# Where two products of a fused attention and gated-FFN kernel stand: both halves of down around the numerator, gate from the low part first, queries in two other banks

### Which function is being tuned?

```python
qkv = relu(einsum('bnc,oc->bno', x, qkv_weight)).reshape(B, N, 3, 32, 8)
q, k, v = ...
v_pad = concatenate([v, ones])
vk   = einsum('bnhe,bnhd->bhed', v_pad, k)
vk_q = einsum('bhed,bnhd->bnhe', vk, q)
y = (vk_q[..., :8] / (vk_q[..., 8:] + 1e-15)).reshape(B, N, 256) @ proj.T + proj_bias
x1 = layernorm(x + y)
h  = silu(x1 @ wg.T) * (x1 @ wu.T)          # 768 hidden, int weights / 127
out = layernorm(x1 + h @ wd.T)
```

### Which lines change?

The products stay the same and so does their number. In a turn, down's float16 products of the second half (`down_top(i - 1, 1, ...)`) now stand ahead of the queries, next to those of the first half, and its float32 ones behind them. Gate and up begin with the low part of x1 where the block's number j is even. Queries go to up 0 and gate 0, and their second half waits until VectorE has read vk out of gate 0; VectorE reads it ahead of `att_of`. ScalarE does a half of x1's top and then a half of the queries' relu, twice, where it did both relus and then both tops. VectorE does both halves of down ahead of `xT_lo_of`.

```diff
-        q_ps, vk_ps = (up_ps[1][:], up_ps[0][:]), gate_ps[0][:]
+        q_ps, vk_ps = (up_ps[0][:], gate_ps[0][:]), gate_ps[0][:]
# ScalarE, attention_step
-                q_relu(i + 2, q_ps)
                 if not any_i and i == 1:
                     act.wait_ge(x1T_whole_ok, 1)
-                x1T_top_spread(i, i)
+                for k in range(KC):
+                    x1T_top_spread(i, i, (k,))
+                    q_relu(i + 2, q_ps, halves=(k,))
# VectorE, made_ahead
                 rden_of(i + 1)
+                vk_of(i + 2, vk_ps)
                 att_of(i + 1)
-                vk_of(i + 2, vk_ps)
                 att_blocks(i + 1)
                 x1T_lo_spread(i)
                 down_blocks(i - 1, 0)
+                down_blocks(i - 1, 1)
                 xT_lo_of(i + 3)
-                down_blocks(i - 1, 1)
# TensorE, gate_up
-                        pe.wait_ge(x1T_top_ok[0], b + 1)
+                        pe.wait_ge(x1T_lo_ok[0], b + 1)
...
-                    first, second = (top, low) if j % 2 == 0 else (low, top)
+                    first, second = (low, top) if j % 2 == 0 else (top, low)
                     add_up(gate, first[0][:1], stop=False)
                     if j == 0:
                         add_up(up, first[1][:1], stop=False)
-                        pe.wait_ge(x1T_top_ok[KC - 1], b + 1)
+                        pe.wait_ge(x1T_lo_ok[KC - 1], b + 1)
...
-                    if j == 0:
-                        pe.wait_ge(x1T_lo_ok[KC - 1], b + 1)
# TensorE, attention_half
                 down_top(i - 1, 0, range(NH // 2, NH))
-                q_of(i + 2, q_ps)
+                down_top(i - 1, 1, range(NH), start=True)
+                q_of(i + 2, q_ps, ahead_of_second=lambda: pe.wait_ge(vk_ok, i + 3))
                 down_low(i - 1, 0, range(NH // 2, NH - 1), stop=True)
                 pe.wait_ge(h_lo_ok[NH - 1], i)
                 down_rows_end(0, wd_hi, h_lo)
-                pe.wait_ge(q_ok[0], i + 3)
-                down_low(i - 1, 1, range(NH), start=True)
-                down_top(i - 1, 1, range(NH - 1), stop=True)
-                down_rows_end(1, wd_top, h_top)
+                down_low(i - 1, 1, range(NH - 1), stop=True)
+                down_rows_end(1, wd_hi, h_lo)
# TensorE, last_attention_half (turn 13)
-                q_of(i + 2, q_ps)
-                down_of(i - 1, (1,))
-                pe.wait_ge(q_ok[0], i + 3)
-                down_of(i - 1, (2,))
+                q_of(i + 2, q_ps, ahead_of_second=lambda: pe.wait_ge(vk_ok, i + 3))
+                down_of(i - 1, (1, 2))
                 num_inputs(NB - 1)
```

More of the change, by code:

```diff
@@ L447, in xT_hi_of, with q_relu @@
                 rounded(xT_hi[:], xT_raw[:], xT_hi_ok)
-            def q_relu(b, banks=(A, B), dst=qT):
-                for k in range(KC):
+            def q_relu(b, banks=(A, B), dst=qT, halves=range(KC)):
+                for k in halves:
                     act.wait_ge(q_mm[k], b + 1)
@@ L473, in attT_hi_spread, with x1T_top_spread @@
                     rounded(by_token(attT_hi, k), spread(attT_raw, k), attT_hi_ok[k])
-            def x1T_top_spread(b, n):
+            def x1T_top_spread(b, n, halves=range(KC)):
                 act.wait_ge(up_mm[NH - 1], b)
-                for k in range(KC):
+                for k in halves:
                     act.wait_ge(x1T_in[k], 16 * n)
```

### What did one profiled run look like?

One profiled execution on the slowest core, in us unless ns is written; L12 is line 12 of the kernel. 1 busy time (PEld: TensorE's weight loads), 2 busy tenths in 40 slices (PEclk: granted clock), 3 DMA queues, 4 the chain that ended last, 5 costly groups with the idle time before them and its releaser, 6 DMA issues.

```text
span 484.9 us, 11299 instructions
## 1 busy us (share of the span) xinstructions
PE 477.2 (98%) x4291; PEld 351.0 (72%) x4291; DVE 415.6 (86%) x939; ACT 258.5 (53%) x445; POOL 89.6 (18%) x98
## 2 busy tenths in 40 slices
PE   9999999999999999999999999999999999899995
PEld 5886777758677676877758677676877768768664
DVE  5788968979799797988979799797988979799896
ACT  4778435555455545545555455545545563365553
POOL 1313110402103030210402103030210402115012
PEclk9999999999999999999999999999999999999999
DMA  8424066284744837467283745737467272561212
GB/s 302 177 89 145 32 218 218 92 281 147 261 172 177 269 104 263 139 242 234 97 298 124 263 170 179 260 106 255 151 240 235 88 263 85 176 218 46 87 56 79
DMA packets 67659, 85.34 MB, mean 176 GB/s; under 512 B 4016, under 2 KB 47024, under 8 KB 67632
## 3 DMA queue, kind: packets, MB, share of 16 engines
q1 hardware_dynamic: 67344, 84.70, 50.9%
q10 hardware_dynamic: 288, 0.26, 0.2%
HBM read 48.24 MB, written 36.18 MB: 174 GB/s over the span
## 4 chain that ended last, share of the span: by engine, by line
PE 78%; DVE 10%; DMA 7%; issue 2%; ACT 1%; POOL 1%; SPq 1%; POOLq 0%; DVEq 0%
PE up_ps L1098 27%; PE abcd_ps L1098 22%; PE gate_ps L1098 21%; PE abcd_ps L1156 3%; DVE h L656 2%; PE gate_ps L1134 2%; DMA att_way<-wg_raw 2%; DVE st L725 2%; DMA wd_raw<-x_way 1%; DVE h_lo L649 1%; DMA x_way<-wu_raw 1%; DVE r L742 1%; DMA down_way<-qT_first 1%; DVE r L777 1%; ACT h_top L431 1%
## 5 line engine op out<-in xcount | busy, mean ns | idle before, releaser
L431 ACT ACTIVATE h_top<-h 128x512 f16<-128x512 f32 (+1 forms) x97 | 60.4, 624 | 71.4 <-DVE h L656 70.8
L345 POOL TENSOR_TENSOR rstd<-ve,minus_half 128x4 f32<-128x4 f32 (+2 forms) x36 | 35.4, 984 | 328.4 <-DVE ve L737 327.2
L649 DVE TENSOR_TENSOR h_lo<-h,h_top 128x512 fp32r<-128x512 f32 (+1 forms) x97 | 63.2, 677 | 25.5 <-ACT h_top L431 25.2
L436 ACT ACTIVATE silu<-gate_ps 128x512 f32<-128x512 f32 x95 | 55.8, 587 | 42.8 <-PE gate_ps L1098 42.6
L656 DVE SCALAR_TENSOR_TENSOR h<-up_ps,silu 128x512 f32<-128x512 f32 x95 | 65.0, 685 | 9.2 <-ACT silu L436 9.2
L1098 PE MATMUL gate_ps<-x1T_lo,wg_hi 128*128 128x512 f32 x192 | 68.5, 438 | 0.0
L1098 PE MATMUL gate_ps<-x1T_top,wg_top 128*128 128x512 f16 x192 | 60.3, 382 | 0.0
L1098 PE MATMUL up_ps<-x1T_lo,wu_hi 128*128 128x512 f32 x192 | 59.8, 392 | 0.0
L1098 PE MATMUL up_ps<-x1T_top,wu_top 128*128 128x512 f16 x192 | 59.7, 379 | 0.0
L428 ACT ACTIVATE kv<-abcd_ps 128x512 f32<-128x512 f32 x54 | 32.2, 599 | 39.7 <-PE abcd_ps L1098 39.7
L368 POOL TENSOR_TENSOR xb<-x_raw,bias_sb 128x1024 f32<-128x1024 f32 x16 | 38.6, 2415 | 51.8 <-DVE den L679 49.6
(11 more groups left out here) (211 smaller groups left out, 932.1 us busy)
## 6 DMA issues: line engine op xcount, KB each, us to landing
x_raw<-x_tok SPq DMA_DIRECT2D x16, 512.0 KB, 3.8
att_way<-wg_raw SPq DMA_DIRECT2D x30, 256.0 KB, 3.6
wkv_raw<-att_way SPq DMA_DIRECT2D x30, 256.0 KB, 3.1
xT_raw<-x_chan SPq DMA_DIRECT2D x14, 512.0 KB, 4.5
x_way<-wu_raw SPq DMA_DIRECT2D x28, 256.0 KB, 2.1
wd_raw<-x_way SPq DMA_DIRECT2D x28, 256.0 KB, 3.0
out<-out_sb SPq DMA_DIRECT2D x14, 512.0 KB, 3.4
x_keep<-r SPq DMA_DIRECT2D x12, 512.0 KB, 2.6
```

Source lines behind the costliest of these rows:

```text
L345: nc.gpsimd.tensor_tensor(rs[:, tiles], ve[:, tiles], minus_half[:, tiles], ALU.pow).then_inc(rs_ok, 1)
L431: nc.scalar.activation(dst, src, ACT.Copy).then_inc(ok, 1)
L436: nc.scalar.activation(silu[:, j % 2, :], gate_ps[bank_of(j)][:], ACT.Silu, scale=WSCALE).then_inc(silu_ok[j], 1)
L649: return nc.vector.tensor_tensor(lo, raw, top, ALU.subtract)
```

### How long did it take before?

| what | value |
|---|---|
| median time | 486.78 us |
| profiled execution: its time, its span | 486.74 us, 484.9 us |
| granted TensorE clock | 1.0 in all 40 slices |
| PE busy | 477.2 us (98%) |
| DVE busy | 415.6 us (86%) |
| ACT busy | 258.5 us (53%) |
| one turn in the loop (first query product to the next) | 29.12 us, PE busy in all of it |
| ends of two float16 products, 128x512, in a run of their like | 0.43 us on |
| ends of two float32 products, 128x512, in a run of their like | 0.455 to 0.46 us on |

### What was expected?

TensorE, busy 98% of the span, was taken to bound the kernel: 486.78 us - 0.4 (loop) + 0.4 (wait in turn 13) gave about 486.8 us, no change. Predicted 486.7 us, range 485.9 to 487.6.

### Faster or slower?

About level: a run takes 0.20% less time than it did.

The changed kernel takes 485.69 us (median of 8 runs, 485.30 to 486.70) beside 486.83 us for the kernel before (8 runs, 486.49 to 487.98): ratio 0.9980, 95% interval 0.9970 to 0.9989. Timed once more on another chip it took 486.45 us (12 runs) beside 486.71 us: ratio 0.9986, interval 0.9973 to 0.9999. So it is faster, by 0.20% in the first comparison and by 0.14% in the second, whose interval comes close to 1.

What follows compares the result with a forecast made beforehand.

Steps and rivals of the forecast that it cites:

- The step on the loop: Loop turns 1 to 12: one type change there and back saved per turn, 0.03 to 0.04 us, 0.4 us in all; no new wait.
- turn 13 gives it back: Turn 13: queries' relus queue behind x1's late tops, so TensorE waits some 0.4 us at the numerator, cancelling the loop's gain.
- The way to slower: Loop's jump: float32 weight loads (0.19 against 0.10 us) showing 0.1 us in twelve turns, about 488.0 us; slower by over 0.2%: 0.11.

### Why was the prediction wrong?

486.7 us was predicted, no change, with a range of 485.9 to 487.6; measured were 485.69 us beside 486.83 (ratio 0.9980, 0.9970 to 0.9989), and on another chip 486.45 beside 486.71 (0.9986, 0.9973 to 0.9999). The kernel is faster.

**The main cause of the gain.** TensorE is busy all through a loop turn, so the order of its products sets the turn's length. With the change a turn passes from float32 to float16 five times and not six, and is 29.093 us long where it was 29.127. Twelve turns give 0.40 us. With all of TensorE's order put back and the rest of the change kept, the turn was 29.127 us and the kernel took 486.84 us beside 486.83 for the kernel before, so the rest of the change carries no gain that can be seen. With low first and top second for each of the six blocks (three more passages) the turn was 29.193 us, and the kernel took 487.70 us where the changed one took 486.45 on that chip.

**The step on the loop was right in its sum.** It said that there and back between the types costs 0.03 to 0.04 us, that one is saved in each of twelve turns, and that this is 0.4 us: measured 0.034 a turn and 0.40 us. It also said that no new wait comes in; the low part of x1 is whole over 1 us before TensorE asks for it. But a passage has no fixed price, and that the sum fitted is in part luck. With gate and up beginning with the top again, or with down's second half put back alone, the turn has six passages as before, yet takes 29.160 us and not 29.127. So two orders with the same count of passages can differ by as much as the change gains in a turn.

**The step that failed is "turn 13 gives it back".** Its wait was there: ScalarE's second relu of the queries stands in line behind x1's late halves, and TensorE waited 0.40 us for it (0.4 had been forecast), and 0.68 us in a second profile. In the changed kernel the wait is also on the chain of work that ended last. What failed is adding it to the time of the kernel before as if TensorE set the pace behind turn 13 there too. It did not: in the kernel before the chain ran through attention's way through DRAM (the last part took 4.36 us from issue to landing on the way out and 3.17 us on the way back), whose parts were back at 426.30 and 427.15 us, and ScalarE waited for them. In the changed kernel they were back at 424.65 and 425.50 us and nobody waited for them. So one hold-up took the place of the other: where TensorE turns x1 next, behind turn 13, it started at 442.03 us and not at 442.35, and TensorE's last product ended 0.40 us earlier than before. Two runs bear out that ScalarE's new order, taken as a whole, adds nothing that shows. With both relus put first in turn 13 the wait was gone, but attention's parts were back only at 426.41 and 427.34 us, and the kernel took 486.49 us, as the changed kernel (486.45). With TensorE's order put back and ScalarE's new order kept, TensorE waited 0.33 us in turn 13, and the kernel took 486.84 us beside 486.83 (ratio 1.0003, 0.9991 to 1.0015). What the wait would cost by itself, with the transfers kept early, was not run. With nothing added for turn 13 the sum would have been 486.78 - 0.4 = 486.4 us.

**The way to slower did not come.** The prediction had priced at 0.1 us a turn that the turn now closes and opens with float32 products across the loop's jump. Across it the ends of the changed kernel's products stay 0.23 us apart and the turn is shorter.

**What stays open is the size.** The first comparison gave 1.14 us less, the second, on another chip, 0.26 us by the medians (0.14% by the ratio); the loop explains 0.40 us, and even a sum with nothing added for turn 13 lies 0.7 us above the 485.69 us. Single executions scatter by about as much where nothing was changed: the first gate product of the kernel comes between 39.66 and 40.30 us in eight profiles, and the pause within turn 13's vk products is 1.21 to 1.74 us. Whether more than chance lies in the first figure was not settled.

### What carries over to other kernels?

Where TensorE never idles, count the passages between operand types in its list and join equal runs across stage borders; price them from the ends of the rows, and expect a few hundredths of a microsecond each. Two moves can be worth something only together: here either alone left six passages and made the turn 0.033 us longer than neither did. Before a new wait near the end is added to the time, look up which chain sets the end at that place in the kernel before: where it is another chain, as attention's transfers here, only what outlasts that chain counts, and the same edit may move that chain too.

### What did the runs show of the hardware?

- In the loop, 128x512 float16 products in a run of their like end 0.216 us apart, and float32 ones 0.227 us (medians), both at the full granted clock. For a lone product of 512 columns the Trainium skill ("TensorE: Matmul & The Clock Gate", section "Back-to-back issue gap") states N / 2.4 + 2.5, about 216 ns, at the full clock; the float16 rows agree, and the float32 rows are 11 ns above it. For a stream of weight loads and products the same section of the Trainium skill states about 131 ns; these rows are such a stream, none comes near that, and the measurement decides.
- From the unrounded ends of ten loop turns: the first float16 product behind a 128x512 float32 one ends 0.232 us after it (0.230 to 0.232 in all eight profiles), so a passage costs 0.016 us on the way in. On the way out the price varies. Eight float32 products in mid-run take 1.81 us; behind float16 they took 1.837 us within gate and up of the kernel before, 1.826 us at its turn's border, and 1.859 us at that border with gate and up beginning with the top again. So the way out costs 0.01 to 0.05 us; what decides was not found. Over a whole turn the change took 0.016 us from the float16 products (7.941 us for 7.957) and 0.017 us from the float32 ones (21.153 for 21.170). With either half of the new order alone the float16 products took what they had before the change, and the float32 ones 0.033 to 0.034 us more.
- A weight load of 128x128 took 189 ns in float32 and 98 ns in bfloat16. That agrees with the Trainium skill (the same page, section "Weight-path perf modes — Fast Weight Load (FWL) and DoubleRow"), by which the fast load is on with 128 weights of a type that isn't FP32. Both loads ran beside products in these rows.
- How fast attention's parts got through DRAM in turn 13 went with ScalarE's order. In the two kernels with both relus first (the one before, and the one with them put back there) the two writes took 2.03 and 2.78 us to issue, and the store ahead of them 4.0 and 4.9 us to land; in the six profiles with the alternating order they took 1.25 or 1.26 us, and 2.7 us. The trace has a candidate for the cause. In those two profiles a 16 KB packet of the instruction queue (`q8 instruction`) starts while the store and the writes are under way, at 419.42 and 418.82 us, and takes 1.22 and 1.92 us; in the other six the packet starts at 422.01 us or later, behind the store's landing. No run moved this packet by itself, so that it slowed the transfers is not shown.
